# Attention scores in a fused attention and mixture-of-experts kernel: from 128-row matmuls over padded heads to matmuls on four 32-row groups

## The edit

The scores of a tile are taken by eight matmuls, each with 32 rows of queries and keys (two heads) and 2 x 77 = 154 columns; the four groups of 32 rows write to four PSUM banks, one for each group. `kblock` is a quarter as large and no longer shares memory with the last expert's low weights. To have four banks for scores, the transposed output, the transposed input, the queries and the projected output share one bank, with waits for it, and the output projection moves to the end of the step on TensorE. VectorE's step is put in another order: one maximum over all four banks in place of two, two subtractions in place of three, the first split of weights between maximum and subtraction, and the reciprocal, output, residual, logits and statistics behind them. Some steps of the routing move by one step.

```diff
-    HEADS_HALF = P // HD
+    ROWS = 32
+    PAIR = ROWS // HD
+    GROUPS_OF_ROWS = P // ROWS
+    GROUP_HEADS = HEADS // GROUPS_OF_ROWS
     FLAT = HEADS * KEYS
     PCH = -(-FLAT // P)
     VW = HD + 1
-    BANK_HEADS = 6
...
-    LOOP_A = (6, 12)
+    LOOP_A = (6, 10)
...
-    BEHIND_MAX = {12: [("top", 0, 0)], 13: [("slots", 0, 0)], 15: [("tables", 0, 0)]}
-    BEHIND_SUB = {12: [("top", 0, 1)], 13: [("slots", 0, 1), ("weights", 0)], 15: [("tables", 0, 1)], 16: [("tables", 0, 2)]}
+    BEHIND_MAX = {11: [("top", 0, 0)], 13: [("slots", 0, 0)], 15: [("tables", 0, 0)]}
+    BEHIND_SUB = {11: [("top", 0, 1)], 13: [("slots", 0, 1), ("weights", 0)], 15: [("tables", 0, 1)], 16: [("tables", 0, 2)]}
...
-        bank = [stack.enter_context(nc.psum_tensor(f"bank{i}", [P, 512], F32)) for i in range(6)]
-        score_banks = stack.enter_context(nc.psum_tensor("score_banks", [P, 2, 512], F32))
+        bank = [stack.enter_context(nc.psum_tensor(f"bank{i}", [P, 512], F32)) for i in range(4)]
+        score_banks = stack.enter_context(nc.psum_tensor("score_banks", [P, GROUPS_OF_ROWS, 512], F32))
...
-        kmask = sb("kmask", [P, HEADS_HALF])
+        kmask = sb("kmask", [P, P // HD])
+        pair_mask = sb("pair_mask", [P, PAIR])
...
-        kblock = low_area[:, (E - 1) * low_words:].rearrange("p (b m h k) -> p b m h k", b=B, m=DK, h=HEADS_HALF)
+        kblock = low_area[:, E * low_words:E * low_words + kblock_words].rearrange(
+            "p (b m h k) -> p b m h k", b=B, m=DK, h=PAIR)
...
-        bank_x, bank_o, bank_pv = bank[0], bank[1], bank[2]
-        bank_p = [bank[3], bank[4]]
-        scores_last = bank[5]
+        bank_x, bank_pv = bank[0], bank[1]
+        bank_p = [bank[2], bank[3]]
+        oT_psum, xnT_psum, attn_psum = bank_x[:, 0:D], bank_x[:, D:2 * D], bank_x[:, D:2 * D]
-        q_psum = bank_x[:, D:2 * D].rearrange("p (k n) -> p k n", k=DK)
+        q_psum = bank_x[:, 0:D].rearrange("p (k n) -> p k n", k=DK)
...
-        xT_psum, hT_psum, y_psum = scores_last[:, 0:D], bank_x[:, :], bank_o[:, 0:D]
+        xT_psum, hT_psum, y_psum = score_banks[:, 2, 0:D], bank_x[:, :], score_banks[:, 3, 0:D]
...
                 for g in range(3):
                     if g == 1 and middle(t, 2, TT + 2):
                         act.wait_ge(oT_in_psum, t - 1)
-                        act.copy(oT.rearrange("p k n -> p (k n)"), bank_o[:, 0:D]).then_inc(oT_ready, 1)
+                        if middle(t, 0, TT - 1):
+                            act.wait_ge(xnT_in_psum, t + 2)
+                        act.copy(oT.rearrange("p k n -> p (k n)"), oT_psum).then_inc(oT_ready, 1)
                     if g == 1 and middle(t, 0, TT - 1):
                         evacuate_xnT(t + 1, other)
...
             def project_q(t, parity):
                 pe.wait_ge(xnT_ready, t + 1)
+                if middle(t, 3, TT):
+                    pe.wait_ge(oT_ready, t - 2)
...
@@ -828,13 +838,12 @@
                     pe.wait_ge(q_ready, t + 1)
                     if middle(t, 1, TT):
                         pe.wait_ge(shifted_ready, t)
-                    for m, h0, h1 in ((0, 0, 6), (0, 6, 8), (1, 8, 12), (1, 12, 16)):
-                        target = scores_last if h0 // BANK_HEADS == 2 else score_banks[:, h0 // BANK_HEADS, :]
-                        at = h0 % BANK_HEADS * KEYS
-                        half0 = m * HEADS_HALF
-                        ins = pe.matmul(target[:, at:at + (h1 - h0) * KEYS], qT[:, m, :],
-                                        kblock[:, parity, m, h0 - half0:h1 - half0, :].rearrange("p h k -> p (h k)"),
-                                        start=True, stop=True)
+                    for m in range(DK):
+                        for g in range(GROUPS_OF_ROWS):
+                            row, at = g * ROWS, m * PAIR * KEYS
+                            ins = pe.matmul(score_banks[:, g, at:at + PAIR * KEYS], qT[row:row + ROWS, m, :],
+                                            kblock[row:row + ROWS, parity, m, :, :].rearrange("p h k -> p (h k)"),
+                                            start=True, stop=True)
                     ins.then_inc(scores_in_psum, 1)
                 transpose_group(t, other, 0)
                 if middle(t, 2, TT + 2):
...
                 transpose_group(t, other, 1)
                 values(t, other, 0, 4)
+                transpose_group(t, other, 2)
+                values(t, other, 4, 8)
+                if middle(t, 0, TT - 1):
+                    project_q(t + 1, other)
+                values(t, other, 8, PCH)
                 if isinstance(t, int) and t == TT + 1:
                     project_out(t)
-                transpose_group(t, other, 2)
-                if middle(t, 0, TT - 1):
-                    project_q(t + 1, other)
-                values(t, other, 4, 8)
-                if middle(t, 2, TT + 1):
-                    project_out(t)
-                values(t, other, 8, PCH)
                 if isinstance(t, int) and t == RANK_STEP:
                     rank_products(0)
                 if middle(t, 3, TT + 3):
                     ins.then_inc(pv_in_psum, 1)
+                if middle(t, 2, TT + 1):
+                    project_out(t)
 
             def project_out(t):
 
                 pe.wait_ge(oT_ready, t - 1)
+                if middle(t, 0, TT - 1):
+                    pe.wait_ge(q_ready, t + 2)
                 for k in range(DK):
-                    ins = pe.matmul(bank_o[:, D:2 * D], oT[:, k, :], wo_sb[:, k, :], start=k == 0, stop=k == DK - 1)
+                    ins = pe.matmul(attn_psum, oT[:, k, :], wo_sb[:, k, :], start=k == 0, stop=k == DK - 1)
                 ins.then_inc(attn_in_psum, 1)
...
+            done(dve.tensor_reduce(pair_mask[:, :], kmask[:, :].rearrange("p (g j) -> p j g", j=PAIR), AX_X, ALU.add))
             for b in range(B):
                 for m in range(DK):
-                    dve.tensor_tensor(kblock[:, b, m, :, :], bcast(kT[:, m, b * KEYS:(b + 1) * KEYS], 1, HEADS_HALF),
-                                      bcast(kmask[:, :], 2, KEYS), ALU.mult).then_inc(blocks_ready, 1)
+                    dve.tensor_tensor(kblock[:, b, m, :, :], bcast(kT[:, m, b * KEYS:(b + 1) * KEYS], 1, PAIR),
+                                      bcast(pair_mask[:, :], 2, KEYS), ALU.mult).then_inc(blocks_ready, 1)
...
             def attention_step(t, parity, pair):
                 other = 1 - parity
-                if middle(t, 3, TT + 3):
-                    dve.wait_ge(st2_ready, t - 2)
-                if middle(t, 5, TT + 3):
-                    dve.wait_ge(rstd2_ready, (t - 4) * 3)
-                if middle(t, 2, TT + 2):
-
-                    dve.wait_ge(pv_in_psum, t - 1)
-                    dve.reciprocal(rden[:, parity:parity + 1, :],
-                                   pv_psum[:, :, HD:VW].rearrange("p h o -> p o h")).then_inc(rden_ready, 1)
-                if middle(t, 3, TT + 3):
-                    dve.bn_aggr(mv2[:, other, :], st2[:, other, :]).then_inc(stats_ready, 1)
-                if middle(t, 2, TT + 2):
-                    dve.wait_ge(rden_ready, t - 1)
-                    dve.tensor_tensor(o_sb.rearrange("p (h d) -> p h d", h=HEADS), pv_psum[:, :, 0:HD],
-                                      bcast(rden[:, parity, :], 2, HD), ALU.mult).then_inc(o_ready, 1)
-                if middle(t, 2, TT + 4):
-                    if not middle(t, 2, TT + 2):
-                        dve.wait_ge(pv_in_psum, t - 1)
-                    if isinstance(t, int) and t == RANK_STEP + 1:
-                        copy_ranks(0)
-                    if middle(t, 4, TT + 4):
-                        dve.tensor_copy(logits[:, bass.ds(t - 4, 1), :], logits_psum.unsqueeze(1)).then_inc(pv_bank_read, 1)
-                    else:
-                        dve.engine_nop().then_inc(pv_bank_read, 1)
+                split_first = isinstance(t, int) and t >= TT
                 if middle(t, 0, TT):
 
                     dve.wait_ge(scores_in_psum, t + 1)
-                    s01 = score_banks[:, :, 0:BANK_HEADS * KEYS].rearrange("p b (h k) -> p b h k", k=KEYS)
-                    s2 = scores_last[:, 0:(HEADS - 2 * BANK_HEADS) * KEYS].rearrange("p (h k) -> p h k", k=KEYS)
-                    nm01 = negmax[:, parity, 0:2 * BANK_HEADS].rearrange("p (b h) -> p b h", b=2)
-                    nm2 = negmax[:, parity, 2 * BANK_HEADS:HEADS]
-                    dve.tensor_reduce(nm01, s01, AX_X, ALU.max, negate=True)
-                    dve.tensor_reduce(nm2, s2, AX_X, ALU.max, negate=True).then_inc(max_ready, 1)
-                    dve.wait_ge(max_ready, t + 1)
+                    scores = score_banks[:, :, 0:GROUP_HEADS * KEYS].rearrange("p g (h k) -> p g h k", k=KEYS)
+                    largest = negmax[:, parity, :].rearrange("p (g h) -> p g h", g=GROUPS_OF_ROWS)
+                    dve.tensor_reduce(largest, scores, AX_X, ALU.max, negate=True).then_inc(max_ready, 1)
```

(79 more changed lines are left out.)

## What the kernel has to compute

```python
def _L0_xattn_ref(Q, K, V, Wq, bq, Wk, bk, Wv, bv, Wo, bo):   # 16 heads of 16
    q = _split_heads(Q @ Wq + bq)
    k = _split_heads(K @ Wk + bk)
    v = _split_heads(V @ Wv + bv)
    scores = jnp.einsum('bhqd,bhkd->bhqk', q, k) / jnp.sqrt(jnp.asarray(HEAD_DIM, q.dtype))
    attn = jax.nn.softmax(scores, axis=-1)
    out = jnp.einsum('bhqk,bhkd->bhqd', attn, v)
    ...
    return out @ Wo + bo
...
def _L0_ffn_ref(x, Wg, W1, W2, W3):          # 8 experts, top 2, 256 -> 512 -> 256
    ...
x = x + jnp.tanh(g_xattn[0]) * _L0_xattn_ref(_layernorm(x, axis=-1), ctx_1024, ctx_1024, ...)
x = x + jnp.tanh(g_ffn[0]) * _L0_ffn_ref(_layernorm(x, axis=-1), ...)
```

## The kernel as it stood

| | before |
|---|---|
| time, median of 3 runs | 405.57 us (402.38 to 406.56) |
| span of the profiled execution | 402.8 us |
| TensorE matmul busy | 351.3 us (87%) |
| VectorE busy | 218.4 us (54%) |
| ScalarE busy | 147.3 us (37%) |
| GpSimd busy | 198.4 us (49%) |

### Profiler output for the unedited kernel

The page is one execution under the profiler, slowest core; times in us unless marked ns, Lnnn a source line. Parts: engine busy times, 40 slices in busy tenths (PEclk is TensorE's granted clock), DMA queues, the critical chain, the costliest instruction groups (busy, mean ns, idle before and its releaser), DMA issues.

```text
span 402.8 us, 7948 instructions
## 1 busy us (share of the span) xinstructions
PE 351.3 (87%) x2134; PEld 262.0 (65%) x2155; DVE 218.4 (54%) x588; ACT 147.3 (37%) x296; POOL 198.4 (49%) x283
## 2 busy tenths in 40 slices
PE   3769999999998877976899949999999999999940
PEld 3448898888987766863556536666666666666630
DVE  1845667766759977651778614444444444444420
ACT  1132554444554342311633304443343334434410
POOL 7726467485865858764158743333333333333330
PEclk9975999999999998555999969999999999999995
DMA  7973474958658485442147543333343333333226
GB/s 202 284 134 109 139 213 129 266 151 254 191 154 251 120 247 144 159 158 79 26 93 178 146 88 44 55 59 57 54 56 58 58 52 52 52 52 52 39 29 218
DMA packets 43833, 49.40 MB, mean 123 GB/s; under 512 B 9628, under 2 KB 34563, under 8 KB 43779
## 3 DMA queue, kind: packets, MB, share of 16 engines
q0 software_dynamic: 15728, 21.96, 26.3%
q1 hardware_dynamic: 27723, 27.09, 23.8%
q10 hardware_dynamic: 360, 0.08, 0.2%
HBM read 36.15 MB, written 15.06 MB: 127 GB/s over the span
## 4 chain that ended last, share of the span: by engine, by line
PE 52%; DMA 22%; POOL 11%; issue 6%; DVE 4%; SPq 1%; ACT 1%; POOLq 0%; DVEq 0%; ACTq 0%
PE score_banks L938 8%; PE score_banks L944 7%; PE score_banks L940 6%; DMA wh_sb<-in_L_ffn_W_dram 5%; DMA accumulator<-probsT,ids 5%; DMA w_piece<-in_L_ffn_W_dram 5%; PE bank L913 5%; POOL sorted_rows L484 4%; PE bank L938 3%; PE bank L940 3%; PE bank L944 3%; PE bank L963 3%; PE bank L878 3%; POOL low_area L510 2%; DMA values_by_head<-low_area 2%
## 5 line engine op out<-in xcount | busy, mean ns | idle before, releaser
L493 POOL DMA_INDIRECT accumulator<-probsT,ids x39 | 61.1, 1566 | 123.2 <-ACT probsT L752 116.3
L1311 DVE TENSOR_TENSOR small_area<-bank,hTh 128x512 bf16<-128x512 f32 x39 | 26.9, 691 | 83.1 <-ACT hTh L743 83.1
L938 PE MATMUL score_banks<-wh_sb,xTh 128*128 x156 | 57.2, 448 | 1.3 <-DVE small_area L1299 1.3
L717 ACT COPY probsT<-bank 128x512 f32<-128x512 f32 (+1 forms) x50 | 28.8, 576 | 72.3 <-PE bank L894 54.2
L913 PEld LDWEIGHTS bank<-vblock,probsT 128*128 128x128 f32 x320 | 46.1, 214 | 4.1 <-DVE vblock L1076 2.3
L944 PE MATMUL score_banks<-wh_sb,small_area 128*128 x156 | 48.6, 392 | 0.0
L913 PE MATMUL bank<-vblock,probsT 128*128 128x34 f32 (+1 forms) x320 | 45.7, 288 | 2.2 <-DVE vblock L1076 2.1
L940 PE MATMUL score_banks<-low_area,xTh 128*128 x136 | 43.6, 391 | 1.5 <-issue 0.2
L484 POOL DMA_INDIRECT sorted_rows<-rows,slot x32 | 32.9, 1029 | 12.4 <-issue 7.8
L752 ACT ACTIVATE probsT<-bank,weight 128x256 f32<-128x256 f32 x39 | 18.5, 474 | 54.2 <-DMA accumulator<-probsT,ids 23.9
L740 ACT ACTIVATE wqo_sb<-score_banks 128x512 f32<-128x512 f32 x39 | 23.3, 597 | 31.0 <-PE score_banks L944 31.0
(11 more groups left out here) (167 smaller groups left out, 644.8 us busy)
## 6 DMA issues: line engine op xcount, KB each, us to landing
wh_sb<-in_L_ffn_W_dram POOLq DMA_DIRECT2D x24, 512.0 KB, 6.5
w_piece<-in_L_ffn_W_dram SPq DMA_DIRECT2D x48, 256.0 KB, 3.5
probs<-sorted_rows SPq DMA_DIRECT2D x39, 130.0 KB, 2.1
accumulator<-rows SPq DMA_DIRECT2D x16, 128.0 KB, 2.4
rows<-in_x_dram SPq DMA_DIRECT2D x2, 896.0 KB, 7.5
sorted_rows<-w_piece SPq DMA_DIRECT2D x9, 130.0 KB
accumulator<-probsT,ids POOLq DMA_INDIRECT x39, 3.8
sorted_rows<-rows,slot POOLq DMA_INDIRECT x32, 3.5
```

The costliest lines, as they stand in the source:

```text
L493: pool.indirect_dma_start(out=acc, out_offset=bass.IndirectOffsetOnAxis(ap=ids[:, j:j + 1].bitcast(U32), axis=0), in_=y_sb[j % 2], in_offs ...
L717: act.copy(probsT[:, c0:c1, :].rearrange("p k n -> p (k n)"), bank_p[(3 * other + g) % 2][:, (c0 - 4 * g) * P:(c1 - 4 * g) * P]).then_inc( ...
L938: pe.matmul(psum, high[:, k, :], wh_sb[:, bass.ds(e, 1), c, n:n + width], start=k == 0, stop=False)
L1311: dve.tensor_tensor(hTl.rearrange("p k n -> p (k n)"), hT_psum, hTh.rearrange("p k n -> p (k n)").bitcast(F32), ALU.subtract).then_inc(hTl ...
```

## On the chip

Run time went up by 2.2%.

| | before | after |
|---|---|---|
| time, median | 405.03 us (402.38 to 406.56) | 413.02 us (412.38 to 415.95) |
| span of the profiled execution | 402.8 us | 411.0 us |
| TensorE matmul busy | 351.3 us | 347.3 us |
| VectorE busy | 218.4 us | 222.0 us |
| first matmul of the expert phase | 182.88 us | 192.25 us |

The ratio is 1.0225 (95% interval 1.018 to 1.0271): slower by about 2%. All of the loss lies ahead of the expert phase, which starts 9.4 us later.

The account below looks back on a forecast made before the run. It took TensorE's chain in the attention phase as the path, with GpSimd's loop nearly as slow: 8 us over ten steps, perhaps 1 at the start, 1 to 2 with scatters, about 10 off 405.6, so 395 us, range 386 to 403.5.

Parts of the forecast that it names:

- The price of the new scores: Attention phase, score matmuls on TensorE: about 1.0 us a step instead of 2.18, so 1.2 us less per step.
- the one from TensorE's saving to the step's time: Attention phase, ten steps before the scatters: about 7.7 us a step instead of 8.5, so 8 us.
- a loop of 8.75 us a step through GpSimd: Attention phase, GpSimd's expert weight loads: 8.75 us a step, shortening only as far as VectorE frees the small buffers sooner.
- The moved split: VectorE's step: one split ahead of the shift frees small buffers somewhat sooner; waits of 1.29 and 1.01 us leave room.
- The start: Start of the kernel: the smaller key blocks save perhaps 1 us.
- the steps with scatters: Attention steps with scatters, behind the ten steps before them: 1 to 2 us saved.
- The forecast's way to a slower kernel: Scores: row groups run singly with drains, 2.5 us; reordered VectorE adds 0.4 us a step; about 412 us; slower 0.07.

## Looking back

### Why the prediction was wrong

It forecast 395 us; the kernel took 413.0 us, 8 us more than before instead of 10 less.

**The price of the new scores was a little better than forecast.** The forecast was about 1.0 us a step in place of 2.18; the trace shows 0.81. In one layout, with the order of the engines the same, sixteen instructions took 0.81 us on 32 rows at full clock and 2.26 us on 128 rows. The Trainium skill, page "TensorEngine Tiling (Array Packing)", section "Overview", gives up to 4 times for a dimension of at most 32; the measured factor is 2.8.

**The step that failed is the one from TensorE's saving to the step's time.** The forecast put the new step at 7.7 us, since TensorE had 1.2 us less to do. It saw a loop of 8.75 us a step through GpSimd, which loads the experts' weights and waits for their pieces, but held that this loop would shorten too, as VectorE's weight split, moved ahead of its subtraction, would free the buffers sooner. (The 8.75 us came from one pair of loads; the mean of four is 8.5.) The loop became longer instead: from issue to issue of these loads two steps took 17.0 us before the change and 18.6 us after it (means of four from about 35 us on), and 16.5 us with the row groups alone, without the new order of the engines. One undisturbed step at full clock did take 7.34 us, but the eight from tile 2 to tile 10 took 77.61 us, 9.7 each, where they had taken 67.22.

The main cause of the slower kernel is that TensorE, made faster, came to wait for VectorE, GpSimd and their weight pieces, and that its granted clock halved behind some of these waits: in those eight steps it stood still for 7.7 us instead of 0.7, and its clock was 0.87 instead of 1.00, which lost about 10 us more (estimated from the mean of the two levels). By the same estimate its work at full clock became about 7 us shorter, so that 7 + 10 - 7 gives the loss; this is a way of adding up the stretch and no separate proof of the shares. These eight steps hold the whole loss, 10.4 us.

**The moved split did the opposite of what was forecast.** It made VectorE's subtraction wait for a transfer: VectorE's waits for weight pieces rose from 5.0 to 28.7 us. The split in that place, put into the old kernel with 128-row matmuls (and with the second split moved up behind the residual), made it 9 us slower (413.8 against 404.7 us). Put behind the subtraction in the new kernel it won 7.2 us in the eight steps, but in the end only 1.7 us (411.35 against 413.02 us; measured against different runs of the old kernel, with ratios whose intervals overlap), as TensorE's clock fell to 0.71 in the next five steps.

**The order is not all of it.** With every engine in its old order and only the score matmuls, their banks and VectorE's maximum and subtraction over them changed, the kernel still took 412.3 us, ratio 1.014 (1.002 to 1.027). In six steps at full clock TensorE now stood still for 6.1 us instead of 0.5, nearly all of it for the attention output that VectorE makes, and the steps took 49.4 us instead of 50.2: of some 1.4 us saved a step 0.14 was left. The five steps from tile 10 to 15 ran at a clock of 0.72, where they had run at 0.97.

**The clock had no term in the sum, and it is a cause.** With 1.28 us a step of matmuls that nothing needs put in front of that wait, the old order with row groups went from 412.3 to 406.6 us (medians; the means are 411.5 and 403.3 us), its clock between tiles 2 and 10 from 0.95 to 1.00 and in the next five steps from 0.72 to 0.91. It then equalled the old kernel (406.3 us), in which TensorE has about as much to do. So in this order the half clock costs 6 to 8 us, and at full clock the row groups are worth next to nothing; the steps there keep the pace of the loops through VectorE and GpSimd, though no run shows which of them sets it. In the new order with both of VectorE's weight splits behind the residual, scores on 128 rows made the kernel faster than scores on 32 rows, 413.9 against 418.6 us, at a clock of 0.95 against 0.83. The Trainium skill, page "TensorE: Matmul & The Clock Gate", section "Part 1: The HAM clock gate", says that the clock follows how busy the engine has been and has two states, half rate and full rate. On the two states the trace agrees, with stretches at 0.50 and at 1.00; but from 84 to 92 us of the new kernel TensorE is shown busy for 8.00 of 8.00 us, and the clock stayed at 0.50.

**Small terms.** The start was forecast to gain 1 us and gained 2.1; the steps with scatters were to gain 1 to 2 us, and the five steps from tile 10 to 15, which hold most of them, lost 1.0. The forecast's way to a slower kernel, groups that run one after another at 2.5 us, did not happen (0.81 us); that its time of 412 us came near is chance.

**What stays open.** For the new order the shares of waiting and of half clock are estimated. With matmuls that nothing needs in front of two of its waits the clock stayed at 1.00, but with so much work that TensorE was busy for 74.53 of 74.94 us in the eight steps. They took 2.7 us less than without that work, yet the kernel took 416.6 us, so this settles nothing on the shares. No run held the clock in the new order without adding work to the path.

### What to carry to other kernels

Before making the busiest engine faster, find from the trace the loops that run through other engines and transfers at nearly its pace: here 8.35 us of TensorE stood against 8.5 us a step from one load of weights to the next, and of 1.4 us saved nearly all became waits. On TensorE a saving that turns into waits can cost more than it saves, through the granted clock (412.3 us, and 406.6 us with the wait filled); look at the clock of each stretch before and after. A step that waits for a transfer does not belong ahead of work that the next engine needs, even if it fills a gap: that cost about 9 us in the old kernel.

### What the runs showed of the hardware that was not expected

Behind a wait of about two microseconds inside dense work the granted clock fell, and it stayed low after TensorE was busy again. Windows of the kernel after (length, busy us (x instructions) of PE, PEld, DVE, ACT and POOL, then the granted clock as a share of the full one, DMA share, GB/s); TensorE waits 1.72 and 0.45 us between 77 and 81 us:

```profile
80.00:84.00 4.00, 3.45 (x32) 2.94 (x25) 3.57 (x9) 2.45 (x5) 1.01 (x3) 0.72 0.32 93
84.00:88.00 4.00, 4.00 (x21) 4.00 (x21) 2.19 (x5) 0.74 (x2) 3.24 (x5) 0.50 0.41 141
88.00:92.00 4.00, 4.00 (x18) 3.82 (x18) 2.12 (x3) 1.74 (x3) 3.10 (x4) 0.50 0.45 127
92.00:96.00 4.00, 4.00 (x30) 3.04 (x30) 2.46 (x6) 0.72 (x2) 1.05 (x4) 0.57 1.17 309
96.00:100.00 4.00, 4.00 (x39) 4.00 (x37) 1.89 (x4) 2.21 (x6) 2.72 (x5) 1.00 0.51 186
```

For over 8 us the engine is shown busy all the time, on the same matmuls as in other steps, at half clock. Waits of 0.75 to 1.2 us in each step, in the old order with row groups, left the clock at 1.00 until one of 2.00 us came. But the length of one wait does not decide it: in the new order with both weight splits behind the residual, the clock fell from 1.00 to 0.50 at about 49.5 and 76.7 us, behind waits of 0.77 and 0.62 us:

```profile
48.05 0.44 PE L911 MATMUL bank<-ident,xg 128*128 128x128 f32 x2 [0.77 <-POOL xg L478]
76.19 0.44 PE L911 MATMUL bank<-ident,xg 128*128 128x128 f32 x2 [0.62 <-POOL xg L478]
```

Before the second of them TensorE had waited 0.38 us as well. What decides stays open.
